# A transformer layer in one launch: norms on ScalarE, softmax sums turned in squares, routing ahead of the last down products, a tail by tiles, a new order

### Which function is being tuned?

```python
x = x + attention(layernorm(x), Wqkv, bqkv, Wo, bo)        # 4 x 512 x 512, 16 heads of 32, one K/V head, causal
x = x + int8_moe(layernorm(x), fside, ctx)                 # per batch element: gate_up 512->512, silu, down 256->512,
                                                           # operands scaled and rounded to integers
x = x + ffn(layernorm(x), ...)

def ffn(x):                                                # 512 -> 1376 -> 512, 8 experts of rank 8, top 2
    scores = sigmoid(x @ W_router)
    w = top2_weights(scores + expert_bias, scores)
    gate = x @ W_gate + (x @ sA_gate @ sB_gate) / 8 + sum_e(w_e * x @ A_gate[e] @ B_gate[e]) / 8
    up   = the same with W_up, sA_up, ...
    hidden = silu(gate) * up
    return hidden @ W_down + (hidden @ sA_down @ sB_down) / 8 + sum_e(w_e * hidden @ A_down[e] @ B_down[e]) / 8
```

### What was edited?

The normalising of the three layer norms goes from VectorE to ScalarE (scale and bias per row; GpSimd makes the bias, minus mean times the inverse deviation). The softmax sums are transposed in 32x32 squares, so that a reciprocal is taken of one column of each square, and spread back by a second transpose; `av` is multiplied straight from PSUM, without a copy. The products with the values and with ones become one step. The next element's `turn3` and its routing come ahead of the last segment's down products of the element before; the last element's last segment goes tile by tile of hidden columns through four banks of `slots`, with the low-rank part (`rank`) as a step of its own. TURNS is new throughout: it holds 329 filler matmuls in place of 471.

```diff
 def attention_steps(b):
         if step:
-            for which in range(2):
-                yield ("values", b, step - 1, which)
+            yield ("values", b, step - 1)
         if idx == 0 and g:
             yield ("sums", b, g - 1)
-        if idx in (1, 2) and g:
-            yield ("context", b, g - 1, idx - 1)
+            for hf in range(2):
+                yield ("context", b, g - 1, hf)
...
+def routing(b):
+    for name in ("low_in", "router", "logits", "route"):
+        yield (name, b)
+def last_segment(b):
+    s, tiles = len(SEGMENTS) - 1, SEGMENTS[-1]
+    if b < BATCH - 1:
+        for k in range(KT):
+            yield ("turn3", b + 1, k)
+        yield ("ad", b, s)
+        yield ("yd", b)
+        yield from routing(b + 1)
+        for tt in range(TT):
+            for j in range(len(tiles)):
+                yield ("down", b, s, tt, j)
+            yield ("rank", b, tt)
+            yield ("store", b, tt)
+    else:
+        for j in range(len(tiles)):
+            if j == len(tiles) - 1:
+                yield ("ad", b, s)
+                yield ("yd", b)
+            for tt in range(TT):
+                yield ("down", b, s, tt, j)
+        for tt in range(TT):
+            yield ("rank", b, tt)
+            yield ("store", b, tt)
+    yield ("dn_load", len(SEGMENTS) * b + s + 1)
...
 TURNS = (
-    "1111A111AA1A11111111AAA1A11A111A1A11111A111AAAWAA1111111111111111XXX1WW111111111XXXX1111111XXX1111111111AXXXXX"
...
+    "AAAAAAAAA6AAAAAAWAAX2X1WX9XXXXAXXXXXXAXWXXX3XWXXXW6XX91AXAAXXAAAXXAAAA1AAWXAAWXAAAAAW4A2AWXWXX5AWXXXAAAXXAXXXA"
...
 POOL
             def inverse_deviation(i, b):
...
+                pool.tensor_tensor(shift[:, i, :], zeros[:, :], mv[:, i, :, 0], ALU.subtract).then_inc(var_link[i].sem, 1)
+                pool.wait_ge(var_link[i].sem, var_link[i].at(b, 2))
+                pool.tensor_tensor(rstd[:, i, :], veps[:, i, :], half[:, KT:2 * KT], ALU.pow).then_inc(var_link[i].sem, 1)
+                pool.wait_ge(var_link[i].sem, var_link[i].at(b, 3))
+                pool.tensor_tensor(shift[:, i, :], shift[:, i, :], rstd[:, i, :], ALU.mult).then_inc(rstd_ready[i].sem, 1)
 ACT
+            def normalise(i, b, src, dst, h):
+                act.wait_ge(rstd_ready[i].sem, rstd_ready[i].at(b, 1))
+                for tt in (2 * h, 2 * h + 1):
+                    act.activation(dst[:, tt, :], src[:, tt, :], ACT.Identity, scale=rstd[:, i, tt:tt + 1], bias=shift[:, i, tt:tt + 1])\
+                       .then_inc(xn_ready[i].sem, 1)
-            def sums(b, g):
...
-                act.activation(rden[:, :], den[:, :], ACT.Copy).then_inc(den_out.sem, 1)
 DVE
-            def normalise(i, b, src, dst, h):
...
             def sums(b, g):
                 dve.wait_ge(pv_done.sem, pv_done.at(b, 4 * g + 4))
-                dve.tensor_copy(cx[:, g % 2, :], av[:, :]).then_inc(av_out.sem, 1)
+                dve.transpose(rden[:, :], den[:, :]).then_inc(den_out.sem, 1)
+                dve.wait_ge(den_out.sem, den_out.at(b, g + 1))
+                squares = rden[:, :].rearrange("p (c r) -> p c r", r=HD)
+                dve.reciprocal(rsum[:, :], squares[:, :, 0]).then_inc(rsum_ready.sem, 1)
+                dve.wait_ge(rsum_ready.sem, rsum_ready.at(b, g + 1))
+                dve.transpose(squares, rsum[:, :].unsqueeze(2).to_broadcast([P, T // HD, HD])).then_inc(rden_ready.sem, 1)
             def context(b, g, hf):
...
-                dve.reciprocal(rden[:, cols], rden[:, cols]).then_inc(rden_ready.sem, 1)
...
-                dve.tensor_tensor(cx[:, g % 2, cols], cx[:, g % 2, cols], rden[:, cols], ALU.mult).then_inc(cx_ready.sem, 1)
+                dve.tensor_tensor(cx[:, g % 2, cols], av[:, cols], rden[:, cols], ALU.mult).then_inc(cx_ready.sem, 1)
 PE
             def down(b, s, tt, j):
...
-                if end and last:
-                    pe.wait_ge(y_lo.sem, y_lo.at(b, 3))
-                    mm = three(ps[:, :], y_g[:, cols], y_u[:, cols], db_h[:, :], db_l[:, :], False, True)
+            def rank_(b, tt):
+                cols = slice(tt * P, (tt + 1) * P)
+                pe.wait_ge(y_lo.sem, y_lo.at(b, 3))
+                three(held["down", tt], y_g[:, cols], y_u[:, cols], db_h[:, :], db_l[:, :], False, True).then_inc(out_ps.sem, 1)
```

More of the change, by code:

```diff
@@ L173, in attention_steps @@
                 yield (("ln1_stats", "ln1_norm")[step - LN1_STEP], 1, h)
-    for which in range(2):
-        yield ("values", b, 15, which)
+    yield ("values", b, 15)
     yield ("sums", b, 3)
@@ L228, in layer_steps, with feed_forward_steps @@
         yield ("ln1_norm", b + 2, h)
-def feed_forward_steps(b):
-    yield ("x2_copy", b)
+def feed_forward_steps():
     for k in range(KT):
[L235 to L251, removed]
-        behind = []
[L253 to L262, removed]
@@ new lines, in feed_forward_steps @@
+        yield ("turn3", 0, k)
+    yield from routing(0)
+    for b in range(BATCH):
+        yield ("x2_copy", b)
+        behind = []
+        for f in range(FT):
+            for name in ("gate", "up"):
+                for k in range(KT + 1):
+                    if f == 0 and name == "gate" and k == KT:
+                        yield ("w_turn", b)
+                        yield ("y", b)
+                    yield (name, b, f, k)
+                    if name == "up" and k == 1:
+                        yield ("gated", b, f)
+            yield ("hid", b, f)
+            yield from behind
+            behind = []
+            for s, tiles in enumerate(SEGMENTS[:-1]):
+                if f == tiles[-1]:
+                    behind = [("ad", b, s)]
+                    for tt in range(TT):
+                        behind += [("down", b, s, tt, j) for j in range(len(tiles))]
+                    behind += [("dn_load", len(SEGMENTS) * b + s + 1)]
+        yield from last_segment(b)
@@ L286 @@
[L286 to L290, removed]
@@ new lines @@
+    "XXAAAAAAAWXAAAAWAAAAAA79AAAAWAAAWAAA4AAAAAWAAAWAAAAAAA99AAAAAAAAAWAAAWAAAAAAAALALA2L5ALWLLLL5AWALAALLLWL15XXXX"
+    "93LL1XXLXXLLLXLLLAXAWLXL995AWXXXXLXLLL9AAAXXXX4XLLLLXXAALXLLLWXXLLL31ALLALAXWAALXXL8AALAAAA1XW9LLLWXLAALAAAXL8"
+    "XLAAXLAAALAL9AAXAAAXLLXLAAX94XLLLWLLWLLAWLLLAALXAXLXXLXAAAAAA2W8ALAAAAAAWALLLAAAAALWAALLAAWAAF6FALAAAAFAAAFAAA"
+    "ALFWWWALAFAAALLLFAFAAFALLAALAFFAFFFFLAALLAFAAFFFXFXFLXLXXFLFFFFFFFLXFXAFFXXXFFFXXXFFFLFFFFFFFLXXFFLLLXLFXFF2FF"
+    "FFAFFFFFLFFLFLXFXALLLFAFLXFXXFFALLFFLFFXAXLLLAXFFLFFXFALFFFLAFFLFFAFLFFFLLFLFLFXFLLLLAFFFLLXFFAFAALFLFFFFLAAXF"
@@ new lines @@
+    "FXXFXXFFLAFAXXFFFFFFFAXFALLFFLFFXFXXFLFFXFFFAFFLFAALLFAFFAAFLAFFFFLLAFAFAFFFFAAAAAALAFLFLAFAXFXFLLFXLAALFAFFAL"
+    "AFLFAFLXAFLLLFFAFALFFAFFAALLFLAAFLAAFFFAFAFFLFFAAFLALFALFFALFFFFAAAAAFFLAAFFAAAAAFAAFAAAAFFFFLLAAFAFLAFFLAAAFF"
+    "LLFLLFFFFFFFAFFFFFFAALFFFFLAAFFALAAFXFXXFFXXFLFFLFXFFXXFFFLFXXXFXAFFXXAFFFXFFLLLFFFFAFFFAXXFFFLLLFFFXXFFXXFFXL"
+    "FFXFFXLLFLAFLXLLLFXAFFFFFAFFFLFLALFLAAAAFAALLFXFFFFLAALFLALFLAALAAFAAALFXFLLFLFFLFLFLLXFXLFFFFLLFFFLFFFFFFFLFF"
+    "FLFLXLFFFLFLLXLLXAAFLFXFFFLFFFLLFFFFAFLXFXFXFLLFFXFFFXLFXFLFLFFFFLLXLFFFLFALLLFAFAALFFAXAFFXFFFAALLLFALFXFFLFF"
@@ new lines @@
+    "ALLLLFFAAAFFAFFFFAAAFAAFLLLFFFLFAAAFFFFFFFFAFFAAFFFAAFFFAAAAAAFFAAAAFAFFFAAAFAFLLLFAAFAAAAAFFAFAAFFFAAFAFAFAAF"
+    "FAFFAFFFFFFFFFAFFFFFLLFFLFFLFFFLFFFLLFLFFFF9FFFLLFLF4LLFFFFFLFLFFFLFFLFFLFFFLLLFFFFLFFFLFFFLFFFLLFFLLFFFFFLLLL"
+    "FFFFLFLLFFFLLFFLFFLFLFFFLLLFFFLFLFFFFFFFFLFLLFFFFLFLFLLLFFFFLLFLFFFFFLLFFFFFLFLFFLFFFLFFLLFLLFFFFLFLLLLFLFFFFF"
+    "FFFFFLFFLLFLFFFFLFFFLFLLLLFFFFFFFFFFFFFFFFFFFFFFFF4F94F5FFFFF7FFFFFFFFFFFFFFFFFFFFFFFFFF994FFFFFFFFFFFFFFFFFFF"
+    "F94FFFFFFFFFFFFFFFFFFFFFFFFFFFFFFFFFFFFFFFFFFFFFLFFFFFFFFFFFFFFFFF94FFFFFFFFFFFFFFFFFFFFFFFFFFFFFFFLFFFFFFFFF9"
@@ L303, in in_order, with streams_of @@
+    "FFL4FFFFFFFFFFFFFFFFFFFFFFFFFFFFFFFFFFFFFFFFFFFFFFFLFFFLFFFFFF2FFFFFFFFF")
+def streams_of():
+    return {"A": [s for b in range(BATCH) for s in attention_steps(b)], "X": [s for b in range(BATCH) for s in maxima_steps(b)],
+            "L": [s for b in range(BATCH) for s in layer_steps(b)], "F": list(feed_forward_steps()), "W": list(preparation_steps())}
 def in_order():
-    streams = {"A": [s for b in range(BATCH) for s in attention_steps(b)], "X": [s for b in range(BATCH) for s in maxima_steps(b)], "L": [s for b in range(BATCH) for s in layer_steps(b)],
-               "F": [s for b in range(BATCH) for s in feed_forward_steps(b)], "W": list(preparation_steps())}
+    streams = streams_of()
@@ L312, with by_tiles @@
 ORDER = in_order()
+def by_tiles(b, s):
+    return b == BATCH - 1 and s == len(SEGMENTS) - 1
 def tenants_of():
@@ L326, in tenants_of @@
             ring.append(step)
+        elif name == "down" and step[4] == 0 and by_tiles(*step[1:3]):
+            slots[step[:-1]] = bank_after(bank, 1)
+            bank = sum(slots[step[:-1]])
         elif name in ("gate", "up") and step[3] == 0 or name == "down" and step[4] == 0:
@@ L373, in program @@
         veps, rstd = sb("veps", [P, 3, TT]), sb("rstd", [P, 3, TT])
```

(88 more changed lines are left out.)

43 lines of the change are left out of this document (2 added, 41 removed).

### What did one profiled run look like?

One profiled execution on the slowest core, in us unless ns is written; L12 is line 12 of the kernel. 1 busy time (PEld: TensorE's weight loads), 2 busy tenths in 40 slices (PEclk: granted clock), 3 DMA queues, 4 the chain that ended last, 5 costly groups with the idle time before them and its releaser, 6 DMA issues.

```text
span 968.1 us, 13886 instructions
## 1 busy us (share of the span) xinstructions
PE 918.0 (95%) x5333; PEld 678.8 (70%) x5333; DVE 616.9 (64%) x945; ACT 316.7 (33%) x545; POOL 313.8 (32%) x394
## 2 busy tenths in 40 slices
PE   6899999799899999999999999999999999889996
PEld 5775588655468787766778877756778777668885
DVE  3476788578976887766557977754677654432222
ACT  3245521346433234353232243434223331121110
POOL 3556723046831141364200331544014142011110
PEclk9899999799899999999999999999999999999999
DMA  9977545345854733476266433372525446535542
GB/s 313 270 277 293 210 162 130 122 141 205 311 205 123 217 128 132 135 275 247 77 194 176 164 116 143 129 283 104 204 87 177 164 175 214 203 108 188 194 146 93
DMA packets 44967, 175.10 MB, mean 181 GB/s; under 512 B 7197, under 2 KB 10269, under 8 KB 34917
## 3 DMA queue, kind: packets, MB, share of 16 engines
q1 hardware_dynamic: 35780, 114.96, 34.3%
q10 hardware_dynamic: 9120, 59.25, 17.7%
HBM read 127.46 MB, written 33.75 MB: 167 GB/s over the span
## 4 chain that ended last, share of the span: by engine, by line
PE 75%; DMA 7%; DVE 4%; SPq 4%; POOL 4%; issue 3%; ACT 2%; POOLq 0%; DVEq 0%; ACTq 0%
PE ring L1000 12%; PE ring L1001 11%; PE ring L1002 11%; PE slots L1073 4%; PE ring L1236 4%; PE av L1104 4%; PE ring L997 3%; PE slots L1090 3%; PE den L1104 3%; PE slots L1000 3%; PE slots L1002 3%; PE slots L1001 3%; SPq L605 3%; DMA qst<-negm_hl 3%; PE slots L1173 2%
## 5 line engine op out<-in xcount | busy, mean ns | idle before, releaser
L775 POOL TENSOR_TENSOR hd_l<-hd,hd_h 128x512 fp32r<-128x512 f32 x44 | 57.4, 1305 | 293.7 <-ACT hd_h L967 293.6
L1000 PE MATMUL ring<-xT_h,gu 128*128 128x512 f32 x352 | 143.0, 406 | 2.0 <-DMA gu<-gu_parts 1.9
L1002 PE MATMUL ring<-xT_h,gu 128*128 128x512 f32 x352 | 138.3, 393 | 0.0
L1001 PE MATMUL ring<-xT_l,gu 128*128 128x512 f32 x352 | 138.1, 392 | 0.0
L1354 DVE TENSOR_REDUCE negm<-slots 128x1 f32<-128x384 f32 (+3 forms) x176 | 105.9, 636 | 35.2 <-PE slots L1073 34.7
L869 ACT ACTIVATE probs<-slots 128x512 f32<-128x512 f32 (+1 forms) x176 | 90.4, 555 | 95.4 <-PE slots L1090 94.9
L742 POOL TENSOR_SCALAR_AFFINE_SELECT probs<-probs 128x128 f32<-128x128 f32 (+2 forms) x176 | 65.5, 386 | 100.3 <-ACT probs L869 99.8
L1000 PEld LDWEIGHTS ring<-xT_h,gu 128*128 128x128 f32 x352 | 66.5, 189 | 20.8 <-issue 8.5
L1599 DVE TENSOR_TENSOR total<-ring,total 128x512 f32<-128x512 f32 x64 | 44.0, 688 | 51.8 <-PE ring L1002 51.6
L1002 PEld LDWEIGHTS ring<-xT_h,gu 128*128 128x128 f32 x352 | 66.5, 189 | 14.8
L1001 PEld LDWEIGHTS ring<-xT_l,gu 128*128 128x128 f32 x352 | 66.8, 190 | 11.8
(11 more groups left out here) (196 smaller groups left out, 1839.3 us busy)
## 6 DMA issues: line engine op xcount, KB each, us to landing
gu<-gu_parts ACTq DMA_DIRECT2D x42, 1280.0 KB, 5.5
dn<-dn_parts SPq DMA_DIRECT2D x12, 1728.0 KB, 7.4
gu_parts<-gu SPq DMA_DIRECT2D x11, 1280.0 KB, 5.8
qst<-qT_h SPq DMA_DIRECT2D x128, 64.0 KB, 2.8
raw_gu<-gu SPq DMA_DIRECT2D x11, 640.0 KB, 7.3
dn_parts<-dn SPq DMA_DIRECT2D x11, 576.0 KB, 7.6
dn<-dn_parts SPq DMA_DIRECT2D x4, 1152.0 KB, 5.2
x_in<-x SPq DMA_DIRECT2D x8, 512.0 KB, 6.3
```

The lines of the kernel that those rows point to most:

```text
L775: pool.tensor_tensor(hd_l[:, i, :], hd[:, i, :], hd_h[:, i, :].bitcast(F32), ALU.subtract).then_inc(hd_lo.sem, 1)
L1000: pe.matmul(out_, w_hi_, m_hi_, start=start, stop=False, skip_group_check=True)
L1001: pe.matmul(out_, w_hi_, m_lo_, start=False, stop=False, skip_group_check=True)
L1002: return pe.matmul(out_, w_lo_, m_hi_, start=False, stop=stop, skip_group_check=True)
```

### What were the times without the change?

| | before |
|---|---|
| median of 3 runs | 974.12 us (972.45 to 978.3) |
| the profiled execution's span | 968.1 us |
| TensorE (PE) busy | 918.0 us, 95% |
| VectorE (DVE) busy | 616.9 us, 64% |
| ScalarE (ACT) busy | 316.7 us, 33% |
| GpSimd (POOL) busy | 313.8 us, 32% |
| mean granted TensorE clock | 0.979 |

### What was expected?

TensorE was taken to bound the kernel, busy 918.0 of 968.1 us. From 974 us, 20 for fillers, 7 for routing ahead, 3 for the tail and 8 for packing were subtracted: 936 us, range 903 to 960.

### What happened to the run time?

The edit saved 3.3% of the run time.

| | before | after |
|---|---|---|
| median of the runs taken side by side | 976.21 us (4 runs) | 942.73 us (938.61 to 944.61, 4 runs) |
| ratio after / before | | 0.9669, 95% interval 0.9635 to 0.9703 |
| the profiled execution's span | 968.1 us | 941.4 us |
| TensorE busy / idle in it | 918.0 / 50.1 us | 902.0 / 39.4 us |
| VectorE, ScalarE, GpSimd busy | 616.9, 316.7, 313.8 us | 552.4, 338.5, 309.5 us |

What follows compares the result with a forecast made beforehand.

Steps and rivals of the forecast that it cites:

- That TensorE bounds the kernel: Whole kernel: TensorE is busy 918.0 us of the 968.1 us span, its products the same before and after.
- 142 fewer fillers are 20 us, if what they waited out is really shorter: Filler matmuls, 0.14 us each: 329 in place of 471 save 20 us, provided the waits they covered shorten.
- better packing of the first 300 us: First 300 us, attention and preparation: the new order's better packing gives perhaps 8 us more.
- Routing ahead should take about 7 us: Between feed-forward rounds: TensorE waits 12.4 us for low-rank and routing chains; routing ahead removes about 7 us.
- the tail's term: Last 28.1 us, TensorE busy for 20.6: the products by tiles fill about 3 us of that gap.
- None of these engines' savings counts by itself: VectorE's and ScalarE's savings count only where attention and preparation wait, in the first 300 us; no separate size given.
- The way to the other side: First 300 us: thinner filling leaves idle time and a lower clock, norms queue on ScalarE: 990 us; slower by over 1%, 0.08.

### Why the prediction came out right, and where its sum was wrong

**The main cause.** The kernel is faster because the new order and the edits fit each other; neither gains by itself. The new order with norms, softmax sums and feed-forward sequence as before took 1013.35 us, 4.6% more than before. Norms on ScalarE, sums by squares and routing ahead in the old order took 995.56 us, 2.5% more. The two together, with the tail by tiles and the paired values besides, took 942.73 us, 3.3% less. Every engine works through its steps in the one order that TURNS lays down, so a shorter step gains only where the order has put work behind it that TensorE needs. One rival is not ruled out: no order laid anew for the old norms, sums and sequence was run. So it is shown that these edits need an order laid for them, and not that a better order needs these edits.

**What each edit is worth inside the new order.** With the softmax sums put back alone the kernel lost 3.7% against the changed one, with the feed-forward sequence put back 2.4 to 3.0%, with the norms put back 1.9%. These add up to 8.0 to 8.6%, about what the kernel loses with all three put back (1.0459 / 0.9669 = 1.082). They are more than the gain because the new order without them starts 4.6% behind the kernel before. The 3.7% also hold a dropped copy of the values, and two full reciprocals that stand back to back in the new order.

**Where the time went.** ScalarE copies each element's turned routing weights early in that element's feed-forward round, and this copy marks the stretches. Up to element 0's copy 10.8 us were gained, from there to element 3's 13.5 us, from there to the end 2.4 us. The same number of products falls into each stretch in both kernels.

**The sum.** The forecast was 936 us and 903 to 960; 942.73 came. Its terms were off in both directions and made up for each other, and that part of the hit is luck:

- That TensorE bounds the kernel, with its products unchanged, was right: its fillers fell by 18.0 us, its idle time by 10.7, and its products took 2.0 us longer.
- "142 fewer fillers are 20 us, if what they waited out is really shorter", with 8 us more for better packing of the first 300 us, was over-sized. Up to element 0's copy there are 28.0 us less of fillers, but products took 12.6 us longer there, at a granted clock of 0.92 in place of 0.95, and idle time grew by 4.7: 10.8 us were left of the 28. With 142 fillers taken away from the kernel before, it took 973.29 us, 0.3% more than the kernel before run beside it.
- "Routing ahead should take about 7 us" of 12.4 us of waits between the rounds began with a wrong reading: 3.9 of the 12.4 us (2.4 for the low part of the hidden columns, 1.5 for that of the low-rank result) lie in the last 28.1 us, where the tail's term counts them again. The waits at these places fell to 0.8 us, but part of them was filled and not removed. At the last element's first product that needs its routing, fillers and wait together took 2.96 us before and 2.95 after. From element 0's copy to the end, idle time fell by 15.4 us and fillers grew by 10.0; a further 10.6 us came from products, which ran at a clock of 1.00 in place of 0.99.
- The same term was under-sized for the new order: with the feed-forward sequence put back there, and the late fillers taken out too, the kernel lost some 23 us, and the stretch from element 0's copy to element 3's became 20.8 us longer, with 19.9 us more idle time. For the old order the term had the wrong sign: by itself, routing ahead cost 1.3% there. Of the three rounds it gained only in the third, where no softmax work is left (138.0 us in place of 142.3), and lost in the two before it.
- The tail by tiles was given 3 us. With the feed-forward sequence put back in the new order, the stretch from element 3's copy to the end took 120.4 us in place of 116.2, so the tail is worth 4.2 us.
- "None of these engines' savings counts by itself" was right, and stronger than meant: norms and sums in the old order relieved VectorE of 67 us and cost 1.6%.
- The way to the other side, waits that come back as idle time and as a lower clock in the first 300 us, came true in part: 17.2 of the 28.0 us that the fillers fell by up to element 0's copy came back as longer products and idle time. From 25 to 100 us the granted clock was 0.82 in place of 0.93. The norms on ScalarE show at the head, where the first transposes begin at 13.55 us in place of 11.48. Over the whole kernel the mean clock hardly moved, 0.976 against 0.979, since the later stretches ran at 1.00.

**Left open.** Which places of the new order let the edits pay was not isolated; for routing ahead in the old order the new waits are shown, not each step that brings them about; and the kernel after was not run without its late fillers.

### What carries over to other kernels?

Where all engines run one fixed order, an edit and the order are one change: test the edit in the old order, the new order without the edit, and both, before saying which of them gained. Count filler matmuls together with idle time, stage by stage: fewer of them can come back as idle time and slower products, and a wait that has gone from the list can have been filled. When a copy out of PSUM is dropped, look at who waits for the bank: here TensorE waited 6.7 us for it in the old order and 0.3 us in the new one.

### What did the runs show of the hardware?

A reciprocal on VectorE costs far more per element than an elementwise product: 128x256 took 1745 ns, 128x16 took 253 ns, so about 6.2 ns for each further element ((1745 - 253) / 240), while a product of 128x256 on VectorE took 0.42 us, 1.6 ns an element. The Trainium skill, "VectorE: DVE Perf Modes", section "First, the fixed hardware budget", says that Reciprocal is an iterated divide with a repeat count of 8. The slope here, several times a product's, fits with that, though no run shows the count. A transpose in 32x32 squares of 128x512 took 0.71 us in either direction, also where it spread one column over 32, so turning, taking 16 reciprocals and turning back (1.68 us) beat two full reciprocals (3.49 us).

A norm as an activation on ScalarE with scale and bias per row took 0.80 us for 128x512, where a plain copy of this size took 0.60 to 0.63 us. The Trainium skill, "ScalarE: Activation LUTs", section "What ACT_TABLE_LOAD costs", gives an activation 186 ns and 0.833 ns an element, and 93 ns more for each operand that is a column per partition; by it the estimate is 0.80 us here, which the trace matches. VectorE had done the same in 0.56 to 0.70 us, so the move did not pay by being faster; that it paid by freeing VectorE's queue is argued, not shown.

A short wait can cost more than its own time. In the kernel before, TensorE waited 1.7 us and, behind nine fillers, 1.8 us for the last element's routing. From 853.5 to 856 us, just behind, its granted clock was 0.50, the lower of its two levels (1.2 GHz), and TensorE's products took 0.63 us each in place of 0.39. In the kernel after, 22 fillers stood in the second of these waits and the first was gone; the granted clock stayed at 1.00, and the products behind took 0.39 to 0.40 us.
